# Triple sums in four 64 by 64 tiles of the array, and moved near weights summed over an innermost pair

**Profiler page.** How to read it: one execution, slowest core, us unless ns; L and a number is a source line. 1 busy time by engine, 2 the same in 40 slices (tenths; PEclk the granted TensorE clock), 3 DMA queues, 4 the chain that set the end, 5 groups by cost and what they waited for, 6 DMA issues and landing times.

```text
span 207.6 us, 8073 instructions
## 1 busy us (share of the span) xinstructions
PE 193.7 (93%) x3462; PEld 168.0 (81%) x3462; DVE 132.0 (64%) x444; ACT 118.2 (57%) x327; POOL 133.4 (64%) x150
## 2 busy tenths in 40 slices
PE   2899999988799999999999999999999979999895
PEld 1555554677788999989999999999999979989784
DVE  6611999999897978776338478782939565604000
ACT  2246878788337758655448476582938666054222
POOL 3777797987777777777777777777777776000000
PEclk9999999999699999999999999999999999999979
DMA  5997000000000110011011010111110011000000
GB/s 134 287 244 207 13 3 13 6 11 16 13 17 16 18 17 16 13 19 16 13 18 19 16 16 16 16 18 17 16 16 17 13 18 19 3 3 3 3 0 0
DMA packets 12487, 6.95 MB, mean 33 GB/s; under 512 B 3346, under 2 KB 12178, under 8 KB 12452
## 3 DMA queue, kind: packets, MB, share of 16 engines
q1 hardware_dynamic: 8356, 4.33, 8.7%
q0 software_dynamic: 4096, 2.11, 6.7%
HBM read 6.43 MB, written 0.00 MB: 31 GB/s over the span
## 4 chain that ended last, share of the span: by engine, by line
POOL 59%; issue 19%; PE 16%; ACT 2%; DVE 1%; DMA 1%; POOLq 1%
POOL rows L272 59%; PE psum L603 16%; DMA rows<-in_rows,idx 1%; ACT blocks L479 1%; POOLq L51 1%; DVE blocks L282 0%; ACT left_space L516 0%; DVE dense_t L283 0%; DVE start_row L280 0%; DVE stems L394 0%; ACT left_space L506 0%; ACT left_space L595 0%; DVE idx L286 0%; ACT pairs L472 0%; ACT y_row L598 0%
## 5 line engine op out<-in xcount | busy, mean ns | idle before, releaser
L272 POOL DMA_INDIRECT rows<-in_rows,idx x128 | 132.2, 1033 | 41.4 <-issue 38.7
L603 PE MATMUL psum<-blocks,pairs 128*64 128x64 f32 (+1 forms) x768 | 51.3, 244 | 2.2 <-issue 1.9
L603 PEld LDWEIGHTS psum<-blocks,pairs 128*64 128x64 f32 (+1 forms) x768 | 46.2, 156 | 8.6 <-issue 7.6
L493 ACT COPY w_sb<-psum 32x128 f32<-32x128 f32 x64 | 16.4, 257 | 16.9 <-PE psum L603 16.2
L479 ACT COPY blocks<-stems 32x256 f32<-32x256 f32 x64 | 25.6, 399 | 0.6
L493 ACT COPY left_space<-psum 32x128 f32<-32x128 f32 x64 | 16.4, 257 | 14.7 <-PE psum L603 14.1
L603 PE MATMUL psum<-w_rest,w_sb 128*128 128x400 f32 x64 | 23.5, 532 | 1.0 <-DVE w_rest L299 1.0
L406 DVE TENSOR_TENSOR pairs<-psum,stems 128x224 f32<-128x224 f32 (+6 forms) x112 | 23.9, 284 | 0.5
L603 PEld LDWEIGHTS psum<-w_rest,w_sb 128*128 128x128 f32 x64 | 12.9, 203 | 11.5 <-issue 2.5
L422 DVE COPY left_space<-psum 128x512 f32<-128x512 f32 x8 | 5.5, 692 | 25.2 <-PE psum L603 25.2
L603 PE MATMUL psum<-left_space,top 128*128 128x128 f32 (+1 forms) x144 | 20.2, 296 | 0.6 <-ACT left_space L516 0.3
(11 more groups left out here) (80 smaller groups left out, 240.4 us busy)
## 6 DMA issues: line engine op xcount, KB each, us to landing
w_sb<-in_L_rec_W SPq DMA_DIRECT2D x4, 512.0 KB, 7.0
rows<-in_rows,idx POOLq DMA_INDIRECT x128, 2.4
top<-in_W_top SPq DMA_DIRECT2D x2, 512.0 KB
w_space<-in_L_rec_W SPq DMA_DIRECT2D x2, 256.0 KB, 3.6
w_sb<-in_L_rec_W SPq DMA_DIRECT2D x4, 128.0 KB, 5.6
ids_sb<-in_ids SPq DMA_DIRECT2D x1, 64.0 KB, 1.9
dense<-in_dense_ctx SPq DMA_DIRECT2D x1, 32.0 KB, 3.5
top_ctx<-in_W_top SPq DMA_DIRECT2D x1, 32.0 KB
```

Of the source, the lines that this page charges most:

```text
L272: pool.indirect_dma_start(rows[:, c % CT, j * D:(j + 1) * D], None, table, bass.IndirectOffsetOnAxis(idx[:, g:g + 1], 0)).then_inc(gathere ...
L493: last = nc.scalar.copy(square_t[c % KEPT][k * F:(k + 1) * F, :, side * X // 2:(side + 1) * X // 2], wide_bank[side * SIDE + F:(side + 1) ...
L603: return nc.tensor.matmul(*args, **kw)
```

**Old kernel.**

- time, median of 3 runs: 208.9 us (208.09 to 210.02)
- the profiled execution: 209.35 us, span 207.6 us
- PE busy: 193.7 us (93%), 3462 matmul instructions
- POOL busy: 133.4 us (64%); 128 gathers, 1033 ns each in the mean, started about every 1.25 us
- DVE, ACT busy: 132.0 us, 118.2 us
- chain that ended last: POOL 59%, issue 19%, PE 16%
- clear of `blocks` (L282, 128x2048): 1.76 us, from 1.73 us on
- copies of squares (L493, 32x128): 257 ns each, 8 in a chunk
- sums of moved near weights (L351): 56 instructions of 160 to 358 ns, in setup

**Reference program.**

```python
def _L0_rec_ref(inputs, W0, W1):            # inputs: (512, 32 fields, 32 numbers)
    x, res = inputs, []
    for W in (W0, W1):                      # W0 (32*32, 128), W1 (32*128, 128)
        z = jnp.einsum('bhd,bmd->bhmd', inputs, x).reshape(b, -1, k)
        x = jnp.einsum('bpd,pj->bjd', z, W)
        res.append(x)
    return jnp.sum(jnp.concatenate(res, axis=1), axis=-1)

e = jnp.stack([tbl_0[ids[:, 0]], ..., tbl_31[ids[:, 31]]], axis=1)
h = jnp.concatenate([_L0_rec_ref(e, W0, W1), dense_ctx], axis=1)
h = jnp.maximum(h @ W_top1 + b_top1, 0.0)
h = jnp.maximum(h @ W_top2 + b_top2, 0.0)
y = h @ W_top3
```

**Modification.**

`blocks` keeps two columns of samples instead of four: samples 0 and 1 of a group stand on partitions 0 to 63, samples 2 and 3 on 64 to 127. Each matmul of `form_chunk` becomes matmuls of 64 rows by 64 weight columns, with a position in the array given by the half of the rows and the half of the output partitions. A chunk has 80 of them (16 for fields and squares, 32 far, 32 near) where it had 32 (8, 16, 8). The two halves of the rows write to different PSUM banks. Fields and squares come first, and one semaphore stands for them and the far sums; the near sums have one semaphore instead of two. The copies out keep their number and sizes with other views; the far copy now comes after the copies of fields and waits for ACT's copies of squares. The clear of `blocks` covers half as much. In setup, each sum of two views of `left` becomes a reduction over an innermost pair of one view. The ids are laid out on the host to match.

```diff
@@ -29,7 +29,9 @@
 CROSS = HALF * HALF
 LW = SQ + CROSS + HALF + SQ
 WIDE = F + HALF
+
 SIDE = P // 2
+TWO = Q // 2
 
 
 QUAD = BANK // P
@@ -61,7 +63,7 @@
         one = sbuf("one", [1, 1])
         rows = sbuf("rows", [P, CT, GC * D])
         stems = sbuf("stems", [P, SLOTS, GC, SIDE])
-        blocks = sbuf("blocks", [P, SLOTS, GC, Q, F])
+        blocks = sbuf("blocks", [P, SLOTS, GC, TWO, F])
         pairs = sbuf("pairs", [P, SLOTS, GC, PAIRS])
 
         w1_sb = sbuf("w1_sb", [P, F, J])
@@ -121,9 +123,15 @@
 
 
 
-        near_bank = [psum[:, n, :].rearrange("p (x h) -> p h x", h=F) for n in range(QPC)]
-        far_bank = psum[:, 2, :].rearrange("p (x h) -> p h x", h=HALF)
-        wide_bank = psum[:, 3, :].rearrange("p (x r f) -> p r f x", r=F // F4, f=F4)
+        WIDE_COL = BANK // 2
+        near_bank = [psum[:, n, :].rearrange("p (x h) -> p h x", h=F) for n in range(2)]
+        far_bank = psum[:, 2:4, 0:WIDE_COL].rearrange("p r (x h) -> p h r x", h=HALF)
+        wide_bank = psum[:, 2:4, WIDE_COL:BANK].rearrange("p r (x k f) -> p k f r x", k=F // F4, f=F4)
+
+        def side_of(sums, side):
+
+            return sums.rearrange("p f (r s x) -> p s f r x", r=2, s=QPC)[:, side]
+
         ps_parts = psum[:, 4, 0:2 * J].rearrange("p (k j) -> p k j", k=2)
         ps_x = psum[:, 5, 0:2 * P].rearrange("p (k x) -> p k x", k=2)
         ps_h1 = psum[:, 6, :].rearrange("p (m x) -> p m x", m=M1)
@@ -196,7 +204,6 @@
         v_turned = sem("v_turned")
         v_added = sem("v_added")
         far_formed = sem("far_formed")
-        wide_formed = sem("wide_formed")
         near_formed = sem("near_formed")
         near_saved = sem("near_saved")
         far_saved = sem("far_saved")
@@ -348,11 +355,13 @@
                     n, row = F4 - s, near_row(s, quarter, 0)
                     i, j = quarter * F4, quarter * F4 + s
                     for c, nc_ in others(quarter):
-                        last = nc.vector.tensor_tensor(
+                        first, second = left_at(i, j, c), left_at(j, i, c)
+                        by_field = left_at(i, j, c + 1) - first
+                        by_pair = left_at(i + 1, j + 1, c) - first if n > 1 else 0
+                        last = nc.vector.tensor_reduce(
                             moved_near[:, c:c + nc_, row:row + n],
-                            left_view(i, j, c, (((0, 0, 1), nc_), ((1, 1, 0), n) if n > 1 else ((0, 0, 0), 1))),
-                            left_view(j, i, c, (((0, 0, 1), nc_), ((1, 1, 0), n) if n > 1 else ((0, 0, 0), 1))),
-                            ALU.add)
+                            view(left, first, (by_field, nc_), (by_pair, n), (second - first, 2)),
+                            mybir.AxisListType.X, ALU.add)
                 return last
 
             def form_moved_near_squares():
@@ -390,7 +399,7 @@
                 if c >= SLOTS:
                     dve.wait_ge(products_ready, c - SLOTS + 1)
                     dve.wait_ge(blocks_ready, c - SLOTS + 1)
-                    dve.wait_ge(near_formed, (c - SLOTS + 1) * QPC)
+                    dve.wait_ge(near_formed, c - SLOTS + 1)
                 nc.vector.transpose(stems[:, c % SLOTS, :, 0:F], rows[:, c % CT, :]).then_inc(stems_ready, 1)
                 nc.vector.transpose(turned[c % SLOTS], rows[:, c % CT, :]).then_inc(rows_turned, 1)
 
@@ -419,14 +428,16 @@
                 if c >= KEPT:
                     dve.wait_ge(parts_summed, c - KEPT + 1)
                 dve.wait_ge(far_formed, c + 1)
-                nc.vector.tensor_copy(far_t[c % KEPT], far_bank).then_inc(far_saved, 1)
-                dve.wait_ge(wide_formed, c + 1)
                 for side in range(QPC):
+                    fields = side_of(field_t[c % KEPT], side)
                     for k in range(F // F4):
-                        last = nc.vector.tensor_copy(
-                            field_t[c % KEPT][k * F:(k + 1) * F, :, side * X // 2:(side + 1) * X // 2],
-                            wide_bank[side * SIDE:side * SIDE + F, k, :, :])
+                        last = nc.vector.tensor_copy(fields[k * F:(k + 1) * F],
+                                                     wide_bank[side * SIDE:side * SIDE + F, k])
                 last.then_inc(fields_saved, 1)
+
+                dve.wait_ge(squares_saved, c + 1)
+                nc.vector.tensor_copy(far_t[c % KEPT].rearrange("p h (r x) -> p h r x", r=2), far_bank
+                                      ).then_inc(far_saved, 1)
 
             turn_rows(0)
             form_products(0)
@@ -464,7 +475,7 @@
 
                 act.wait_ge(stems_ready, c + 1)
                 if c >= SLOTS:
-                    act.wait_ge(near_formed, (c - SLOTS + 1) * QPC)
+                    act.wait_ge(near_formed, c - SLOTS + 1)
                 slot = c % SLOTS
                 fields = stems[:, slot, :, 0:F]
                 nc.scalar.activation(stems[:, slot, :, F:WIDE], fields[:, :, HALF:F], ACT.Square)
@@ -476,7 +487,7 @@
                 for q in range(Q):
                     yield
                     own = slice(q * D, (q + 1) * D)
-                    last = nc.scalar.copy(blocks[own, slot, :, q, :], fields[own, :, :])
+                    last = nc.scalar.copy(blocks[own, slot, :, q % TWO, :], fields[own, :, :])
                 last.then_inc(blocks_ready, 1)
                 yield
 
@@ -487,16 +498,16 @@
             def save_near(c):
                 if c >= KEPT:
                     act.wait_ge(parts_summed, c - KEPT + 1)
-                act.wait_ge(wide_formed, c + 1)
+                act.wait_ge(far_formed, c + 1)
                 for side in range(QPC):
+                    squares = side_of(square_t[c % KEPT], side)
                     for k in range(F // F4):
-                        last = nc.scalar.copy(
-                            square_t[c % KEPT][k * F:(k + 1) * F, :, side * X // 2:(side + 1) * X // 2],
-                            wide_bank[side * SIDE + F:(side + 1) * SIDE, k, :, :])
+                        last = nc.scalar.copy(squares[k * F:(k + 1) * F],
+                                              wide_bank[side * SIDE + F:(side + 1) * SIDE, k])
                 last.then_inc(squares_saved, 1)
-                for quad in range(QPC):
-                    act.wait_ge(near_formed, c * QPC + quad + 1)
-                    nc.scalar.copy(near_t[c % KEPT][:, :, quad * X // 2:(quad + 1) * X // 2], near_bank[quad]
+                act.wait_ge(near_formed, c + 1)
+                for r in range(2):
+                    nc.scalar.copy(near_t[c % KEPT][:, :, r * X // 2:(r + 1) * X // 2], near_bank[r]
                                    ).then_inc(near_saved, 1)
 
             def save_parts(c):
@@ -606,32 +617,36 @@
                 pe.wait_ge(blocks_ready, c + 1)
                 pe.wait_ge(products_ready, c + 1)
                 slot = c % SLOTS
-                if c:
-                    pe.wait_ge(far_saved, c)
-                for g in range(GC):
-                    for half in range(2):
-                        other = slice((1 - half) * HALF, (2 - half) * HALF)
-                        last = mm(psum[half * SQ:(half + 1) * SQ, 2, g * SQ:(g + 1) * SQ],
-                                  pairs[:, slot, g, NEAR + half * SQ:NEAR + (half + 1) * SQ],
-                                  blocks[:, slot, g, :, other], start=True, stop=True)
-                last.then_inc(far_formed, 1)
+                halves = [slice(n * SIDE, (n + 1) * SIDE) for n in range(2)]
                 if c:
                     pe.wait_ge(fields_saved, c)
                     pe.wait_ge(squares_saved, c)
+                    pe.wait_ge(far_saved, c)
                 for n in range(QUAD):
-                    for side in range(QPC):
-                        g = side * QUAD + n
-                        last = mm(psum[side * SIDE:(side + 1) * SIDE, 3, n * P:(n + 1) * P], stems[:, slot, g, :],
-                                  blocks[:, slot, g, :, :].rearrange("p q h -> p (q h)"), start=True, stop=True)
-                last.then_inc(wide_formed, 1)
-                for quad in range(QPC):
-                    if c:
-                        pe.wait_ge(near_saved, (c - 1) * QPC + quad + 1)
-                    for n in range(QUAD):
-                        g = quad * QUAD + n
-                        last = mm(psum[:, quad, n * P:(n + 1) * P], pairs[:, slot, g, 0:NEAR],
-                                  blocks[:, slot, g, :, :].rearrange("p q h -> p (q h)"), start=True, stop=True)
-                    last.then_inc(near_formed, 1)
+                    for side, columns in enumerate(halves):
+                        for r, own in enumerate(halves):
+                            g = side * QUAD + n
+                            mm(psum[columns, 2 + r, WIDE_COL + n * SIDE:WIDE_COL + (n + 1) * SIDE],
+                               stems[own, slot, g, :], blocks[own, slot, g, :, :].rearrange("p q h -> p (q h)"),
```

(23 more changed lines are left out.)

**Estimate beforehand.** The prediction took POOL's gathers to bound the kernel until the rows of the last chunk but one land at 166.95 us, then PE. Savings of 0.85 + 1.65 + 0.7 = 3.2 us gave 205.7; it predicted 205.8 us, range 203.9 to 210.8.

**Effect.** The kernel now needs 3.0% more time.

The changed kernel took 217.6 us in the median of 4 runs (214.10 to 219.09), the kernel before 208.7 us beside it. The ratio is 1.030, with a 95% interval of 1.018 to 1.042. The change made the kernel slower where 205.8 us had been forecast; whether by more than 2%, the interval leaves open.

A forecast was written before the change was run, and what follows sets the result against it.

The forecast's parts named there:

- The tiles work side by side, an instruction costs about 14 ns and a form 2.2 us: In PE's form of a chunk: 160 instructions in four 64 by 64 tiles, 1.65 us less for the last chunk but one.
- Only the start of the gathers and the last two forms count: At the end: PE waits 1.29 us before forming the last chunk but one, so earlier PE savings only lengthen that wait.
- Half of the clear of `blocks` brings the gathers forward by 0.85 us: Ahead of POOL's first gather: the clear takes 1.76 us, half gives back about 0.85 us, and every later gather moves too.
- The last sums start 0.7 us earlier behind the last form: In the last chunk: ACT's copies end the wait; first sums ready after about 1.3 us, last sums about 0.7 us earlier.
- The reductions lie in setup and should not show: In setup: the reductions lie before PE's wait, so they were given no effect on the time.
- Slower, if each instruction costs 27 ns whatever its tile: 213.5 us: In 13 chunks in a row: forms of 4.3 us, 0.5 us more each, ending near 213.5 us; slower by over 1%: 0.22.

**Why the prediction was wrong.**

The main cause of the loss is the supply of PE's instructions. The four tiles of 64 by 64 turn the 64 pairs (weight load and matmul) of a form into 160, PE takes them faster than they come, and it stops inside the stream: 16 pauses of 0.4 to 1.9 us, 17.6 us in all, every one on a grid of 127 pairs, which is one packet of the instruction queue. Where the pauses were dense, a packet started every 3.9 us, 31 ns for each pair, and each pause ended 2.3 to 2.9 us after the start of one. Three runs show it as the cause. With the tiles alone the kernel took 214.9 us, 1.038 of its base; with the near sums in tiles of 64 by 128, so 32 pairs fewer in a form, it took 208.6 us, 0.997 of its base, without one pause on the grid, though its forms were 0.83 us longer than undisturbed ones with four tiles. And with each matmul of the sums split in two in the old kernel, 128 pairs more in a chunk and nothing of the change, the kernel took 243.5 us, with 20 pauses on the same grid. The Trainium skill, "Runtime: NRT & Kernel Launch", section "Instruction fetch mechanics", says that an engine's stream is refilled in blocks of 16 KiB, the next one while the current one runs, and calls the cost of crossing a block "mostly hidden". The size agrees with the trace (0.64 MB in 39 packets); "mostly hidden" holds for the old stream, and not for the new one.

- **The tiles work side by side, an instruction costs about 14 ns and a form 2.2 us.** Right in kind, a little short: an undisturbed form took 2.65 us, 16.5 ns for a pair, against 3.85 us before. The fault is not in this term but in taking it for all chunks of the tail as if the next instruction were always at hand. The form of the last chunk but one started at 178.04 us and took 4.02 us with its pause, more than the old one.
- **Only the start of the gathers and the last two forms count, since PE waits for rows before the last chunk but one, and whatever PE saves earlier lengthens this wait.** This step failed: PE saved nothing earlier, it lost time. The step rested on the old kernel's wait of 1.29 us. Of the changed kernel's 9.6 us more span, 7.1 arise between the form of chunk 3 and that of the last chunk, in a stretch that was held to have slack. The pauses there on the grid come to 14.0 us. The granted clock is 0.92 and 0.91 over 68.6 to 90 and 90 to 110 us: three times, the third in the last chunks, it fell to the lower level, 1.2 GHz, behind pauses of 1.3 to 1.7 us, and the sums that followed took 5.13, 4.95 and 5.29 us instead of 3.63, some 4.5 us more (two other pauses of 1.6 us were followed by no fall). Against these 18.5 us stand 12 forms that would each be 1.2 us shorter, 14.4 us; waits at the starts of forms grew from 1.6 to 2.8 us, for DVE's products. That makes 5.3 of the 7.1 us, and the rest stays open.
- **Half of the clear of `blocks` brings the gathers forward by 0.85 us.** The clear took 0.91 us instead of 1.76, as said, and the gathers started 1.27 us earlier (3.36 us instead of 4.63); with the reductions the last one ended 8.3 us earlier. It was worth nothing, because PE no longer waited for rows.
- **The last sums start 0.7 us earlier behind the last form, since the first sums are ready after about 1.3 us of PE.** They started 0.4 us earlier (5.18 us instead of 5.58). Right in kind, the time to the first sums was mis-sized: ACT's copies of squares began 1.73 us behind the start of the form instead of 2.13. From there on both kernels are alike, and ACT's near copies, which end 0.22 us before the sums start, set the end.
- **The reductions lie in setup and should not show.** They do show, on both sides. The same sums took DVE 12.6 us instead of 8.8. With the reductions alone the kernel took 209.7 us, 1.016 of its base (1.010 to 1.022), and the form of chunk 3 started 2.3 us later; in the whole change the form of chunk 1 waits 4.37 us for DVE. With the near sums in tiles of 64 by 128, where the pauses are all but gone, the kernel took 1.027 of its base with the reductions and 0.997 without them. In return, two gathers of 5.6 us each on POOL during two-input sums became one of 4.2 us. The Trainium skill, "SBUF — State Buffer", section "SBUF: two separate sides", says that VectorE and GpSimd share a pair of ports under an exclusive lock, which VectorE can hold for an operation with two SBUF inputs, against a GpSimd operation that reads SBUF. The trace agrees: the gathers read their indices from SBUF, and those of 5.62 and 5.63 us stand beside two-input sums, while beside the reductions a gather took 0.94 us.
- **Slower, if each instruction costs 27 ns whatever its tile: 213.5 us.** The time was close by luck, the mechanism was another. No such floor exists for one instruction, as the 16.5 ns show. What is limited is the mean over a packet of 127 pairs, and that mean, 31 ns where pauses were dense and 26 ns at the closest two packets of any run, lies around the 27 ns at which the old kernel's sums ran. The prediction gave a slower kernel a chance of 0.22, and all that it had for this side was that no row showed an instruction below 27 ns. The row that would have told more was the instruction queue's, 27 packets for 3462 pairs, with packets in the old trace 3.6 to 8.3 us apart from 60 us on.

Even without the pauses the tiles bring nothing here: 0.997 of the base. In chunks without a tower step DVE's round sets the pace. In the old kernel its products end at 82.36 us and the form starts at 82.46; with the tiles alone and fewer pairs they end at 84.28 and the form starts at 84.38, in a period of 8.4 us instead of 8.1. DVE's copies now start only after both fields and far sums are formed, 1.8 us behind the start of a form instead of 1.2, which fits the longer period, but no run put that order back alone.

Open: how far the pauses vary between runs (214.1 to 219.1 us for the same kernel), what sets the 3.35 us between packets, and how the loss of the reductions splits between DVE's longer setup and the half clock behind PE's wait in it.

**What to carry to other kernels.**

Before cutting matmuls into more and smaller tiles, compare the time in which PE will run the pairs of one packet with the time from one packet of the instruction queue to the next: work that uses up its 127 pairs faster than packets can follow each other, 3.4 to 3.9 us or 27 to 31 ns a pair here, stalls however well the tiles overlap. A pause released by "issue" inside a run of like instructions, at equal steps of the instruction count, is this limit. A wait of one engine near the end is no proof of slack before it if the change slows that engine throughout.

**What the runs showed of the hardware.**

- PE's instructions came in packets that hold 128 pairs (127 and a wait or two), the same in every run: 27 packets for 3462 pairs, 35 for 4486, 39 for 4998, 43 for 5510. No two started less than 3.35 us apart, and a pause on the grid ended 2.2 to 3.0 us after the start of one, in the changed kernel, with the tiles alone and with the sums split.
- Four tiles of 64 by 64 ran 160 pairs in 2.65 us. Two tiles of 64 by 128 for the near sums cost 0.83 us more with 32 pairs fewer.
- A reduction over an innermost pair took 6.29 us for 28 instructions where the two-input sum took 4.38, and let POOL's gather go on: 0.94 us where it had been 5.62.
